# The second mixture layer: expert slots that carry their residual row, and a scatter straight to the output

**Profile.** One profiled execution on the slowest core, in us unless ns is written; L12 is line 12 of the kernel. 1 busy time (PEld: TensorE's weight loads), 2 busy tenths in 40 slices (PEclk: granted clock), 3 DMA queues, 4 the chain that ended last, 5 costly groups with the idle time before them and its releaser, 6 DMA issues. The chain is left out here.

```text
span 1314.5 us, 22608 instructions
## 1 busy us (share of the span) xinstructions
PE 1053.0 (80%) x7224; PEld 642.3 (49%) x7224; DVE 802.4 (61%) x2358; ACT 561.2 (43%) x1728; POOL 352.9 (27%) x498
## 2 busy tenths in 40 slices
PE   4585959575546679999999999999999999995690
PEld 3473738372112345555555565555555555553360
DVE  5776777673223646577667667767666766775222
ACT  3323233321001145565566566557556655672110
POOL 0000000003133334532551452254245132200204
PEclk9696868677566789999999999999899999997696
DMA  7510002007995211110110110011011011100344
GB/s 247 161 53 0 20 0 100 0 20 218 263 248 142 87 29 33 40 33 11 43 42 6 36 42 23 19 42 42 0 42 42 10 32 42 32 10 5 92 148 148
DMA packets 38096, 85.53 MB, mean 65 GB/s; under 512 B 7682, under 2 KB 19748, under 8 KB 34596
## 3 DMA queue, kind: packets, MB, share of 16 engines
q1 hardware_dynamic: 30884, 70.84, 19.4%
q0 software_dynamic: 3200, 9.43, 2.4%
q10 hardware_dynamic: 3968, 4.72, 1.0%
HBM read 56.14 MB, written 12.06 MB: 52 GB/s over the span
## 5 line engine op out<-in xcount | busy, mean ns | idle before, releaser
L1027 ACT ACTIVATE pc<-bank,nm 128x128 f32<-128x128 f32 x1024 | 292.6, 375 | 200.3 <-DVE nm L1232 198.5
L1409 PE MATMUL bank<-kd,qT 128*128 128x512 f32 x512 | 284.9, 639 | 4.2 <-DMA kd<-kb 4.2
L1232 DVE TENSOR_REDUCE nm<-bank 128x4 f32<-128x512 f32 x256 | 176.5, 689 | 142.0 <-PE bank L1409 139.3
L1379 PEld LDWEIGHTS bank<-idn,pc 128*128 128x128 f32 x1024 | 124.7, 142 | 168.4 <-issue 109.2
L1379 PE MATMUL bank<-idn,pc 128*128 128x128 f32 x1024 | 157.0, 276 | 20.8 <-DVE pcT L1213 18.3
L125 POOL TENSOR_SCALAR onehot<-iota_t,idx1f 128x128 bf16<-128x128 f32 x256 | 149.4, 600 | 8.7 <-POOLq L957 4.5
L1227 DVE TENSOR_TENSOR bank<-bank,mk 128x512 f32<-128x512 f32 x128 | 89.3, 697 | 86.8 <-PE bank L1409 83.5
L898 POOL TENSOR_TENSOR rot<-qk,sinv 128x256 f32<-128x256 f32 x16 | 9.8, 612 | 374.7 <-ACT qk L986 374.7
L1391 PE MATMUL bank<-pcT,vv 128*32 128x128 f32 x2048 | 109.7, 286 | 0.4 <-DVE pcT L1213 0.4
L1409 PEld LDWEIGHTS bank<-kd,qT 128*128 128x128 f32 x512 | 77.5, 191 | 43.7 <-issue 38.6
L1290 PE MATMUL bank<-shared,onehot 128*128 128x256 bf16 x768 | 94.9, 279 | 3.5 <-PEq L605 2.7
(11 more groups left out here) (233 smaller groups left out, 1602.0 us busy)
## 6 DMA issues: line engine op xcount, KB each, us to landing
wgu<-in_w_gu SPq DMA_DIRECT2D x16, 1408.0 KB, 28.9
kd<-kb SPq DMA_DIRECT2D x128, 128.0 KB, 2.4
wd<-in_w_d SPq DMA_DIRECT2D x16, 704.0 KB
rows<-row SPq DMA_DIRECT2D x16, 160.0 KB, 1.8
rows<-zrow SPq DMA_DIRECT2D x20, 128.0 KB
X<-in_x SPq DMA_DIRECT2D x4, 512.0 KB, 5.4
shared<-in_ctx SPq DMA_DIRECT2D x4, 512.0 KB, 6.3
cT<-in_ctxT SPq DMA_DIRECT2D x16, 128.0 KB, 2.0
```

The lines of the kernel that those rows point to most:

```text
L1027: last = sc.activation(pr[u % 4][:, h, :], score[u % 4][:, h * P:(h + 1) * P], ACT.Exp, bias=nm[:, u % 4, h:h + 1])
L1232: v.tensor_reduce(nm[:, u % 4, :], sp4, axis=AX.X, op=ALU.max, negate=True).then_inc(s["nm_ready"], 1)
L1379: last = t.transpose(trp[:, h * P:(h + 1) * P], pr[w % 4][:, h, :], idn[:, :])
L1409: t.matmul(score[u % 4][:, :], qT[p][:, c, :], kd[p][a][:, c, 4 * i:4 * i + 4, :], start=True, stop=True).then_inc(s["sc_ready"], 1)
```

**Starting point.**

| | before |
|---|---|
| time, median of 3 runs | 1330.62 us (1316.96 to 1334.48) |
| span of the profiled execution | 1314.5 us |
| TensorE busy | 1053.0 us (80%) |
| VectorE busy | 802.4 us (61%) |
| ScalarE busy | 561.2 us (43%) |
| GpSimd busy | 352.9 us (27%) |
| moved by DMA | 85.53 MB, mean 65 GB/s |
| mean granted TensorE clock | 0.875 |

**Reference program.**

```python
def _L1_ffn_ref(inputs, gate_weight, w1, w2):      # C = 320 slots in each of E = 8 experts
    probs = softmax(tokens @ gate_weight.T)
    top1 = argmax(logits)
    ranks = cumsum(one_hot(top1), axis=0) - 1
    mask = one_hot(top1) * (ranks < C)
    weight = mask * probs
    ...
    dispatch = einsum('tec,th->ech', sec_mask, tokens)
    hmid = gelu(einsum('ech,ehi->eci', dispatch, w1), approximate=False)
    expert_out = einsum('eci,eih->ech', hmid, w2)
    out = einsum('tec,ech->th', combine_weights, expert_out)

x = x + tanh(g_xattn[0]) * _L0_xattn_ref(_layernorm(x), ctx, ...)
x = x + tanh(g_ffn[0])   * _L0_ffn_ref(_layernorm(x), ...)
x = x + tanh(g_xattn[1]) * _L1_xattn_ref(_layernorm(x), mask, ctx, ...)
x = x + tanh(g_ffn[1])   * _L1_ffn_ref(_layernorm(x), ...)
```

**Patch.** A row of `rows2` grows from 256 to 514 numbers: the normalised row, the residual row of the token, its weight (already times the tanh gate) and its token number. Empty slots hold zeros and a token number out of bounds. In the last stage an expert's output is multiplied by the weight and added to the residual row of its slot as it is taken out of PSUM, and GpSimd scatters the finished rows to the output by token number. Before that X is stored whole, for the tokens that have no slot. The slots' loads move to the SP queue, w1 is loaded for all experts in the third stage, w2 for all experts at the start of the last, and the loops over pairs of experts are unrolled.

```diff
-    rows2 = nc.dram_tensor("rows2", [SLOTS2, H], F32, kind="Internal").ap()
-    youts = nc.dram_tensor("youts", [SLOTS2 + 1, H], F32, kind="Internal").ap()
+    rows2 = nc.dram_tensor("rows2", [SLOTS2, ROW2], F32, kind="Internal").ap()
...
-                        sp.dma_start(rows2[c * P:(c + 1) * P, :], zrow[:, 0:H]).then_inc(zero_out, 16)
+                        sp.dma_start(rows2[c * P:(c + 1) * P, :], zrow[:, :]).then_inc(zero_out, 16)
...
-                    for q in range(2):
-                        sp.dma_start(w1s[q][:, :, :], w1[:, q, :, :]).then_inc(w1_in[q], 16)
-                        sp.dma_start(w2s[q][:, :, :], w2[:, q, :, :]).then_inc(w2_in[q], 16)
+                    sp.dma_start(w1s[:, :, :, :], w1).then_inc(w1_in, 16)
...
+                        if slot == 22:
+                            v.tensor_copy(xn4[p][:, H:2 * H], batch(b)).then_inc(s["end_done"], end.one())
...
-                            v.tensor_tensor(wt2[:, bass.ds(b, 1)], sm[:, 4:5], sm[:, 6:7], ALU.mult).then_inc(s["end_done"], end.one())
+                            v.scalar_tensor_tensor(xn4[p][:, WCOL:WCOL + 1], sm[:, 4:5], tanh_g[:, 3:4], sm[:, 6:7], ALU.mult, ALU.mult).then_inc(s["end_done"], end.one())
...
+                    def load_rows(e):
+                        sp.dma_start(xe[:, e, 0:2, :], rows2[e * CAP2:e * CAP2 + 2 * P, :].rearrange("(c p) n -> p c n", p=P)).then_inc(rows_in[e], 16)
+                        sp.dma_start(xe[0:64, e, 2, :], rows2[e * CAP2 + 2 * P:(e + 1) * CAP2, :]).then_inc(rows_in[e], 16)
+
+                    load_rows(0)
+                    load_rows(1)
+                    sp.dma_start(out, X[:, :, :]).then_inc(x_out, 16)
+                    for e in range(2, E2):
+                        load_rows(e)
...
+                    for e in range(E2):
+                        act.dma_start(w2s[:, e, :, :], w2[:, e, :, :]).then_inc(w2_in[e], 16)
...
-                    for b in range(B):
-                        pool.indirect_dma_start(yg[:, b, :], None, youts, bass.IndirectOffsetOnAxis(ap=slot_g[:, b:b + 1], axis=0),
-                                                bounds_check=SLOTS2, oob_is_err=False).then_inc(yg_in[b], 16)
+                    pool.wait_ge(x_out, 16)
+                    for e in range(E2):
+                        pool.wait_ge(rows_in[e], 32)
+                        pool.wait_ge(s["y_sb"], e + 2)
+                        for j, (o, m) in enumerate(CH2):
+                            pool.indirect_dma_start(out_rows, bass.IndirectOffsetOnAxis(ap=xe[0:m, e, j, TCOL:ROW2].bitcast(U32), axis=0),
+                                                    ye[0:m, e, j, :], None, bounds_check=TOK - 1, oob_is_err=False).then_inc(y_out, 16)
+                    pool.wait_ge(y_out, 16 * 3 * E2)
...
+                    def outputs(e):
+                        dve.wait_ge(rows_in[e], 32)
+                        dve.wait_ge(s["y_ready"], e + 1)
+                        for j, (o, m) in enumerate(CH2):
+                            last = v.scalar_tensor_tensor(ye[0:m, e, j, :], pb[6 + j // 2][0:m, (j % 2) * H:(j % 2) * H + H],
+                                                          xe[0:m, e, j, WCOL:WCOL + 1], xe[0:m, e, j, H:2 * H], ALU.mult, ALU.add)
+                        last.then_inc(s["y_sb"], 1)
```

More of the change, by code:

```diff
@@ L33 @@
 ROW = H + E1
+ROW2 = 2 * H + 2
+WCOL, TCOL = 2 * H, 2 * H + 1
 NH, HD = 32, 8
@@ L104, in build @@
         rs_t, rs_h = sb("rs_t", [P, W1]), sb("rs_h", [P, W1])
-        zrow = sb("zrow", [P, ROW])
+        zrow = sb("zrow", [P, ROW2])
+        tok = sb("tok", [P, B], U32)
         shared = sb("shared", [P, B * 3 * H], BF16)
         parts = shared[:, :].rearrange("p (j k h) -> p j k h", k=3, h=H)
-        slot_g = sb("slot_g", [P, B], U32)
-        wt2 = sb("wt2", [P, B])
         iota_t = sb("iota_t", [P, P])
@@ L234, in _ @@
                     sp.wait_ge(zero_made, 2)
-                    sp.dma_start(rows1[TOK:TOK + 1, :], zrow[0:1, :]).then_inc(zero_out, 16)
-                    sp.dma_start(youts[SLOTS2:SLOTS2 + 1, :], zrow[0:1, 0:H]).then_inc(zero_out, 16)
+                    sp.dma_start(rows1[TOK:TOK + 1, :], zrow[0:1, 0:ROW]).then_inc(zero_out, 16)
                     for c in range(SLOTS2 // P):
-                        sp.dma_start(rows2[c * P:(c + 1) * P, :], zrow[:, 0:H]).then_inc(zero_out, 16)
+                        sp.dma_start(rows2[c * P:(c + 1) * P, :], zrow[:, :]).then_inc(zero_out, 16)
                     store_rows(NIT - 1)
-                    sp.wait_ge(zero_out, 16 * (2 + SLOTS2 // P))
+                    sp.wait_ge(zero_out, 16 * (1 + SLOTS2 // P))
                     for p in range(W1):
@@ L246, in _ @@
                     gp, did = nc.gpsimd, Count()
-                    gp.memset(zrow[:, :], 0.0).then_inc(zero_made, 1)
+                    gp.memset(zrow[:, 0:TCOL], 0.0).then_inc(zero_made, 1)
+                    gp.memset(zrow[:, TCOL:ROW2], 1.0e9).then_inc(pool_done, did.one())
+                    gp.iota(tok[:, :], [[1, B]], base=0, channel_multiplier=B).then_inc(pool_done, did.one())
                     gp.iota(iota_e[:, :], [[1, E1]], base=0, channel_multiplier=0, allow_small_or_imprecise_dtypes=True).then_inc(pool_done, did.one())
@@ L758, in build @@
         phase34 = ExitStack()
-        w1s = [sb(f"w1s{q}", [P, HC, H], where=phase34) for q in range(2)]
-        w2s = [sb(f"w2s{q}", [P, HC, H], where=phase34) for q in range(2)]
-        w1_in, w2_in = [sem(f"w1_in{q}") for q in range(2)], [sem(f"w2_in{q}") for q in range(2)]
+        w1s = sb("w1s", [P, E2, HC, H], where=phase34)
+        w1_in, w2_in = sem("w1_in"), [sem(f"w2_in{e}") for e in range(E2)]
         with ExitStack() as ph:
@@ L798, in build @@
             atT = sb("atT", [P, HC, P], where=ph)
-            xn4 = [sb(f"xn4{p}", [P, H], where=ph) for p in range(2)]
+            xn4 = [sb(f"xn4{p}", [P, ROW2], where=ph) for p in range(2)]
             x4T = sb("x4T", [P, HC, P], where=ph)
@@ L1135, in routed @@
                         if slot < 6:
-                            normalise(slot + 7, 1, s["end_done"], end, xn4[p][:, :], batch(b))
+                            normalise(slot + 7, 1, s["end_done"], end, xn4[p][:, 0:H], batch(b))
                         if slot == 5:
-                            normalise(13, 1, s["end_done"], end, xn4[p][:, :], batch(b))
+                            normalise(13, 1, s["end_done"], end, xn4[p][:, 0:H], batch(b))
                             dve.wait_ge(s["x4_free"], b + 1)
-                            normalise(14, 1, s["end_done"], end, xn4[p][:, :], batch(b))
+                            normalise(14, 1, s["end_done"], end, xn4[p][:, 0:H], batch(b))
                             dve.wait_ge(s["end_done"], end.n)
@@ L1192, in routed @@
                             v.tensor_copy(sl[p][:, :], sm[:, 8:9]).then_inc(s["end_done"], end.one())
-                            v.tensor_scalar(slot_g[:, bass.ds(b, 1)], sm[:, 8:9], float(SLOTS2), None, ALU.min).then_inc(s["end_done"], end.one())
+                            v.tensor_copy(xn4[p][:, TCOL:ROW2].bitcast(U32), tok[:, bass.ds(b, 1)]).then_inc(s["end_done"], end.one())
                             dve.wait_ge(s["end_done"], end.n)
@@ L1454, in build @@
         with ExitStack() as ph:
-            xe = [sb(f"xe{q}", [P, 3, H], where=ph) for q in range(2)]
+            xe = sb("xe", [P, E2, 3, ROW2], where=ph)
             xeT = [sb(f"xeT{q}", [P, HC, CAP2], where=ph) for q in range(2)]
             mid = [sb(f"mid{q}", [P, HC, CAP2], where=ph) for q in range(2)]
[L1458 to L1461, removed]
+            ye = sb("ye", [P, E2, 3, H], where=ph)
+            w2s = sb("w2s", [P, E2, HC, H], where=ph)
+            out_rows = out.rearrange("p b h -> (p b) h")
+            names = ["xt_ready", "xt_sb", "h_ready", "h_sb", "y_ready", "y_sb"]
             s = {n: sem("d_" + n) for n in names}
[L1463 to L1466, removed]
+            rows_in = [sem(f"rows_in{e}") for e in range(E2)]
+            x_out, y_out = sem("x_out"), sem("y_out")
             with nc.Block() as block:
@@ L1469, in _ @@
                 def _(sp):
[L1471 to L1477, removed]
+                    def load_rows(e):
[7 more added lines that the diff above has]
+                    for e in range(E2):
+                        sp.wait_ge(rows_in[e], 32)
                 @block.scalar
@@ L1481, in _ @@
                     sc = nc.scalar
[L1482 to L1486, removed]
+                    for e in range(E2):
+                        act.dma_start(w2s[:, e, :, :], w2[:, e, :, :]).then_inc(w2_in[e], 16)
+                    for e in range(E2):
+                        act.wait_ge(s["h_ready"], e + 1)
                         for m in range(HC):
-                            last = sc.activation(mid[q][:, m, :], pb[2 + 2 * q + m][:, 0:CAP2], ACT.Gelu)
+                            last = sc.activation(mid[e % 2][:, m, :], pb[2 + 2 * (e % 2) + m][:, 0:CAP2], ACT.Gelu)
```

(76 more changed lines are left out.)

**Predicted.** TensorE was taken to set the last stage's pace until the last output matmuls, with a serial 30.3 us after. Terms: 22 - 9 - 2 - 2 + 1 = 10 us less, giving 1321 us, between 1303 and 1335.

**Outcome.** Run time went down by 0.8%.

The changed kernel takes 1307.69 us (median of 20 runs, 1298.83 to 1314.2), the kernel before 1317.64 us (20 runs): a ratio of 0.992, 95% interval 0.9895 to 0.9945. That is 10 us less, with 7 to 14 us inside the interval.

A forecast was written before the change was run, and what follows sets the result against it.

The forecast's parts named there:

- The serial end: After the last matmul of the last stage: 8.5 us would stay of 30.3 us, gaining 22 us.
- The front: Start of the last stage: expert 2's rows land near 1246 us, where transposes had begun at 1237.5; 9 us lost.
- the clock term: Front of the last stage: perhaps 2 us more lost at half clock.
- The strongest way to a slower kernel: Last stage's front at about 150 GB/s: 29 us lost, time about 1340 us; slower by over 2% given 0.04.
- VectorE's copy of the residual row: One more VectorE copy per batch, which may cost 2 us in all.
- A loop's bookkeeping gap: The bookkeeping gap of a loop falls away, saving 1 us.
- The wider zero fill and the larger load of w1: Both fall in stretches that don't wait for them; no cost was entered in the sum.

**Why the prediction was right.**

Main cause. The changed kernel is 0.8% faster (1307.69 against 1317.64 us) because, of 24 scatters of finished rows, 1.28 us apart, all but the last three are started under the matmuls of later experts. The stretch from the last matmul to the end fell from 30.3 to 9.15 us. With every scatter held back until the last expert was finished, and nothing else changed, that stretch was 35.6 us and the kernel was 1.0% slower than the one before (1332.75 against 1321.21 us, 0.6% to 1.4%). So it is where the scatters stand, not what they move, that pays: the overlap is worth 26.5 us (35.6 - 9.15). Rows that arrive later at the front of the stage took back most of the 8.8 us by which the last matmul now comes later.

The forecast was 1321 us, 10 us less than a median of 1330.6 that stood on three runs. Over 20 runs of each the difference is 10 us, as forecast, but the kernel before takes 1317.64 us and not 1330.6, so the time itself came out 13 us under the forecast. That it still lies in the stated range (1303 to 1335) is owed to the range's width. The terms, one by one:

- **The serial end, 22 us less.** The prediction left three multiply-adds, three scatters and a landing, 8.5 us, of 30.3. Measured: 9.15 us, a gain of 21.2. The price of a scatter was read from the old gathers (1.0 us plus 0.3 between two) and held: 955 ns on average, 0.30 us between. The row of a scatter isn't its arrival: the last one ends at 1293.33 us and the span at 1296.8, 3.5 us later. The Trainium skill says in "Perfetto Trace Analysis", section "DMA Instruction — SWDGE (GPSIMD)", that such a row ends when the descriptors are written and not when the data has moved; this trace agrees, with those 3.5 us.
- **The front, 9 us lost, and 2 more at half clock.** The prediction let expert 2's rows queue behind 1.3 MB of other rows and 2.1 MB of X while 2.1 MB of weights shared the engines, and had them land after about 20 us at 300 to 330 GB/s. They landed 20.1 us after the first load was issued (1238.97 against 1218.83), and over these 20.1 us the DMA engines moved 325 GB/s, some 6.5 MB where 6.2 had been estimated: bytes and rate were both about right. Their transposes start 7.2 us later in the stage than before (20.3 against 13.1). The second row below shows the clock term: the hidden layer of expert 1, soon after TensorE had waited 2.98 us for the rows, takes 3.74 us at a mean granted clock of 0.63 (1.00 is full speed), so for part of it at the half level; before, it took 2.35 us at a clock of 1.00 (1238.72 to 1241.07). That is 1.4 us. Together with 0.3 us ahead of the last expert's outputs, the last matmul comes 8.8 us later in its stage, against 11 predicted. One execution doesn't fix this number: with the scatters held back, which leaves the front as it is, the clock behind the wait was 0.50 to 0.52 and the last matmul came 10.3 us later than before. The rows give length, busy us and instructions of PE, PEld, DVE, ACT and POOL, then granted clock, DMA share, GB/s:

```profile
1218.83:1238.97 20.14, 8.34 (x20) 4.39 (x20) 1.78 (x4) 2.05 (x3) 0.00 (x0) 0.56 0.98 325
1240.49:1244.23 3.74, 3.74 (x10) 2.52 (x10) 0.89 (x2) 0.00 (x0) 0.00 (x0) 0.63 1.07 235
```

- **What the front consists of.** Storing X behind all row loads brought the last matmul 4.4 us forward; holding back six of the eight w2 loads 3.6 us; both 7.4 us, and then the kernel took 1297.87 us against 1321.21 before, 1.7% less. So the loss is what stands ahead on the rows' own queue and what shares the engines from the other one, the two causes that the prediction named, of similar size as far as single executions tell. The 1.4 us that stayed are what is left for the wider rows, their move to the SP queue and the longer gap ahead of the last outputs; no run separates these. The Trainium skill says in "DMA: Bandwidth & Descriptors", section "Queues, rings and completion order", that a DMA engine takes the descriptors of one queue in order and takes turns between queues. The traces agree: work ahead on the same queue (X) and work on another one (w2) both delayed the rows.
- **The strongest way to a slower kernel** was a front that moves only 150 GB/s, the rate of the middle of the stage before. That figure was a rate of demand and not of the engines: there the DMA share was 0.45. With the share at 1.04, from 1225 to 1239 us, the changed kernel moved 375 GB/s, and 325 GB/s over the whole wait for expert 2's rows.
- **VectorE's copy of the residual row, 2 us.** Probably too much. The copy takes 0.28 us per batch. From the last score matmul of the third stage to the start of the last stage, where a batch's end is serial, it is 36.0 us with it and 35.3 without, 0.7 us more; in the five executions of kernels with the copy it is 36.0 to 36.5. From the first to the last score matmul no cost shows, 723.4 us with the copy and 724.7 without (459.4 to 1182.8, 464.2 to 1188.9), but these five executions spread from 719.5 to 725.6 us, so a cost of 1 or 2 us there isn't excluded.
- **A loop's bookkeeping gap, 1 us saved.** Wrong in kind. The gap of 1.15 us before the last expert's outputs was not the loop: that matmul writes the PSUM banks that VectorE must first empty of the expert before. The copies that empty them ended at 1281.07 and the matmul started at 1281.17. With the loop unrolled the gap is 1.47 us, since three multiply-adds (1.26 us) empty the banks in place of two copies. Timelines of the kernel before (L1551 is the second copy, L1593 the outputs' matmuls) and of the changed kernel (L1519 the multiply-adds, L1555 the outputs' matmuls):

```profile
1280.66 0.41 DVE L1551 COPY ye<-bank 64x256 f32<-64x256 f32 x1
...
1281.17 2.97 PE L1593 MATMUL bank<-w2s,mid 128*128 128x256 f32 x12 [1.15 <-issue]
```

```profile
1280.30 2.90 PE L1555 MATMUL bank<-w2s,mid 128*128 128x256 f32 x12
...
1283.30 1.26 DVE L1519 SCALAR_TENSOR_TENSOR ye<-bank,xe 128x256 f32<-128x256 f32 x3 [3.83 <-PE bank L1555]
...
1284.66 2.97 PE L1555 MATMUL bank<-w2s,mid 128*128 128x256 f32 x12 [1.47 <-issue]
```

- **The wider zero fill and the larger load of w1, nothing.** The zeros were issued from 210.8 us on and the w1 load at 431.74, both long before anything reads them; from w1's issue to the first score matmul it is 27.7 us after and, from the same place in the order, 27.7 us before (436.48 to 464.2).

The sum by these two executions: 21.2 - 8.8 - 0.7 = 11.7 us less, inside the interval of the timed runs (7 to 14). The terms that were off (2.2 us too much loss at the front, its gap included, and 1.3 on the copy; 0.8 us too much gain at the end and 1.0 for the loop) cancelled in part; that the sum met the measured 10 us so closely is in part luck, while its two large terms each came out within about 2 us.

**What to carry to other kernels.**

A serial end of many small indirect DMAs is worth moving under the engine that sets the pace, even when there are more of them afterwards: count what still stands behind the last matmul. Then look at what the rearrangement puts at the other end of the stage: here the front took back 8.8 of 21.2 us, most of it through a large store and weights that stood ahead of or beside the first rows, and reordering the transfers without changing a byte returned 7.4. An "issue" gap ahead of a matmul (one for which the profile shows no wait) is no proof of bookkeeping; look whether another engine has just emptied the bank that the matmul writes.

**What the runs showed of the hardware that was not expected.**

The same instructions up to the last stage reached it at very different times. The changed kernel and the four edits of its last stage don't differ before it, yet their profiled executions began it at 1218.8, 1219.8, 1224.7, 1226.0 and 1232.5 us. In these, the third stage's score matmuls began at 459.4, 460.8, 469.2, 464.8 and 470.4 us, so the spread of 11 to 14 us mostly arises in the first two stages. Its cause is open; single executions can't show a change of 10 us here, and the timed medians or the length of one stage can.

A busy share of the DMA engines of about 1 didn't stand for one rate. In the changed kernel they moved 375 GB/s at a share of 1.04 from 1225 to 1239 us, with rows, X and w2 in flight, and 244 GB/s at 1.08 in the 11 us after it, when X and w2 had landed and rows of later experts were nearly all that was left. The 300 to 330 GB/s that scaling up the partly busy stretches had suggested was met by the 325 GB/s over the whole wait for expert 2's rows, and by neither stretch. Why the rows alone go at the lower rate wasn't tested.
